# A transformer kernel's prologue on one core: keys and values of batch 0 multiplied around the query products, the context loaded ahead of the query weights, and rows of ones written beside the norm

## The chip, the cores and the metric

One core of a Trainium2 chip. Its engines run side by side, each in the order of its own instructions, and wait for one another by semaphores: TensorE (PE in the profile) multiplies, VectorE (DVE) and ScalarE (ACT) work on vectors, GpSimd (POOL) is a slower vector engine, SyncE (SP) issues transfers from and to memory. Matrix products land in eight banks of PSUM. The metric is the time of one execution on the device in microseconds (us), the median of several.

## What is computed

Four layers over x (8 batches x 56 tokens x 128), each added to x with a gate: cross attention to a context of 1500 tokens per batch (16 heads of 8), a mixture of 8 experts, a second cross attention (16 heads of 64, one key head), and a quantized feed-forward part with a convolution. The change touches the start of the first one only:

```
z = layernorm(x)
q = z @ Wq.T + bq            # 16 heads of 8
k = ctx @ Wk.T + bk          # 1500 keys per batch
v = ctx @ Wv.T + bv
attn = softmax(q k^T / sqrt(8)); out = attn v
```

## The kernel before

Queries and keys are split into two bf16 parts, high and low, so that bf16 products keep enough digits. The softmax needs each query's largest score first: the "M" products multiply high queries and high keys of a batch (7 row tiles of 128 queries and heads x 3 chunks of 500 keys, 21 products) into bank 0 or 1 in turn, and VectorE reduces each to a maximum per row (L715). Two banks mean that product c waits until reduction c-2 is done.

In the steady state each batch's step does scores, exponentials and values, and beside them the keys ("K"), values ("V") and maxima ("M") of the next batches. The **prologue** does this for batch 0 with nothing beside it. In the order of the code:

- SP issues the loads of x and an identity, of the query weights wq0 (three pieces, three of bq0, and qmask; semaphore w_in), of the key weights (wkT, bk0; k_in), the context of batch 0 (xT, 750 KB), value weights (v_in), the context of batch 1. Then it waits for the queries of each group g and copies their masked form from QS to QM (L434, semaphores qm0 to qm3), then stacks keys (`stack(0)`, twelve transfers to KS), then fetches batch 2.
- POOL clears parts of wq0 and bq0, computes the norm's reciprocal root (L576 to L581), and then waits for the first M product before it writes the constants: zeros behind the keys (KS_pad), ones in rows 96 to 127 of KS (KS0, 6016 words per row), ones among the values (VS0), a tile of ones.
- VectorE clears QM (L684), takes the norm's statistics, writes z (L679, four pieces) and casts the identity to bf16 (L687). Then for each of four query groups g it writes the low part (L890) and three masked copies (L893); then three low parts of the keys (L695), then the 21 reductions (L715) and their maximum (L721), then three low parts of batch 1's keys.
- ScalarE copies zT (L1185), writes each group's high part (L1198) and its first masked copy (`mask`, L1190), then the keys' high parts (L1130), the values (L1136, L1138), batch 1's high parts.
- TensorE transposes z (L1303), multiplies the four query groups (L1486, two passes each), keys c0 to c2 of batch 0 (L1323, two passes each), and then M products (L1341), with the values V (L1330, eight products each) behind M products 4, 6 and 8 and the keys of batch 1 behind 11, 14 and 17. Keys and values of batch 0 share banks 5 to 7, so V k waits for the low part of K k. The first scores (L1373) wait for all of it.

Of the kernel before, what the change touches and what calls it, by code (L numbers as in the profile page):

```python
# [30 lines left out]
CH, NCH = 500, 3  # L31
# [157 lines left out]
def build(nc, t, out):  # L189
    ctx = ExitStack()  # L190
    with ctx:
# [215 lines left out]
        def _(sp):  # L407
# [3 lines left out]

            load(x[:], t["x"].rearrange("(n b) s d -> (b s) n d", b=2), x_in, "x_in")
            load(ident[:], t["c_ident"], x_in, "x_in")
            for r in range(3):
                load(wq0[:, :, r, :], t["wqT"].rearrange("d (g n) -> d g n", g=4), w_in, "w_in")
                load(bq0[32 * r:32 * r + 32, :], t["L0_xattn_bq"].rearrange("(g p) -> p g", p=32), w_in, "w_in")
            load(qmask[:], t["c_qmask"], w_in, "w_in")
            load(wkT[:], t["wkT"], k_in, "k_in")
            load(bk0[:], t["L0_xattn_bk"].rearrange("(p o) -> p o", o=1), k_in, "k_in")

# [1 line left out]
                sp.dma_start(xT[:, b % 2], t["ctxT"][b]).then_inc(A0[f"ctx_in{b % 2}"], 16)  # L422

            fetch(0)
            load(wvT[:], t["wvT"], v_in, "v_in")
            load(mmask1[:], t["c_mmask1"], v_in, "v_in")
            fetch(1)
# [127 lines left out]
        @block.gpsimd  # L555
        def _(pool):

            def put(name, dst, value):

                nc.gpsimd.memset(dst, value).then_inc(fill, 1)  # L560
                filled[name] = max(filled.values(), default=0) + 1
                pool.wait_ge(fill, filled[name])

            put("wq0", wq0[:, :, 3, :], 0.0)
            put("bq0", bq0[96:128, :], 0.0)
            put("half", powers[:, 0], -0.5)
            put("three_halves", powers[:, 1], 1.5)

            def estimate_rstd(var, r, tmp, n, width, done):

                p = slice(0, n)
                def step(ins):
                    ins.then_inc(done[0], 1)
                    done[1] += 1
                    need(pool, done[0], done[1])
                step(nc.gpsimd.tensor_tensor(r, var, powers[p, 0, 0:width], ALU.pow))  # L576
                step(nc.gpsimd.tensor_tensor(tmp, var, r, ALU.mult))
                step(nc.gpsimd.tensor_tensor(tmp, tmp, r, ALU.mult))
                step(nc.gpsimd.tensor_tensor(tmp, tmp, powers[p, 0, 0:width], ALU.mult))
                step(nc.gpsimd.tensor_tensor(tmp, tmp, powers[p, 1, 0:width], ALU.add))  # L580
                return nc.gpsimd.tensor_tensor(r, r, tmp, ALU.mult)  # L581

            token_steps = [E["rstd_step"], 0]

            def token_rstd(k):

                row = [sm1[0:RT, i, :] for i in range(5)]
                pool.wait_ge(E["var_ready"], k + 1)
                estimate_rstd(row[2], row[4], row[3], RT, NTT, token_steps).then_inc(E["rstd_ready"], 1)
                pool.wait_ge(E["rstd_ready"], k + 1)  # L590

            def context_rstd(b, par):

                need(pool, A1["stats_v"], STATS * (b + 1))
                estimate_rstd(st_work[0:KT, par, 2, :], stb[0:KT, b, :], st_work[0:KT, par, 3, :], KT, NT, [A1["rstd"], 6 * b])\
                    .then_inc(A1["rstd"], 1)
                need(pool, A1["rstd"], 6 * (b + 1))

            def sum_tiles(s, first, end):

                for t_ in range(first, end):
                    add_tile(nc.gpsimd, pool, A1, s, 0, t_)
                    if t_ in ADDED_BY_POOL:
                        add_tile(nc.gpsimd, pool, A1, s, 1, t_)
                need(pool, A1["sum0"], (NT - 1) * s + end - 1)

            def max_rows(A, b):

                pool.wait_ge(A["max_final"], b + 1)
                need(pool, A["max_row"], 2 * b)  # L610
                nc.gpsimd.tensor_tensor(MB[:], mx[:][..., None].broadcast_to([128, L0.tiles, 32]),  # L611
                                        mmask1[:][:, None, :].broadcast_to([128, L0.tiles, 32]), ALU.mult)\
                    .then_inc(A["max_block"], 1)

            token_rstd(0)

            pool.wait_ge(A0["max_scores"], 1)
            put("KS_pad", KS[0:96, :, :, NK:NK_PAD], 0.0)
            put("KS0", KS[96:128].rearrange("p a g n -> p (a g n)").bitcast(fp32), WORD_OF_ONES)
            put("VS0", values_[:].rearrange("p (m n) -> p m n", n=40)[:, :, 24:32], 1.0)  # L620
            put("ones", ones[:], 1.0)
            pool.wait_ge(v_in, counts["v_in"])
            for b in range(B):
                max_rows(A0, b)
            context_rstd(0, 0)
            context_rstd(1, 1)
            token_rstd(1)

            pool.wait_ge(E["z_ready"], 2)
            for b in range(3):  # L630
                put("KS1", low_keys(b)[64:128].bitcast(fp32), WORD_OF_ONES)
            context_rstd(2, 0)
            pool.wait_ge(E["expert_added"], 1)
            put("QB1", QB[96:128].rearrange("p b n -> p (b n)").bitcast(fp32), 0.0)
            for b in range(3, B):
                context_rstd(b, b % 2)
            token_rstd(2)
            max_rows(A1, 0)

            for s in range(B):  # L640
                sum_tiles(s, 1, MAX_ROWS_TILE)
                if s + 1 < B:
                    max_rows(A1, s + 1)
                sum_tiles(s, MAX_ROWS_TILE, NT)
            token_rstd(3)
# [3 lines left out]
        def _(v):  # L649
# [234 lines left out]
                    for kind, c, b, bk, _ in items:  # L884
                        item(A, L, kind, c, bk, b, b)

            v.wait_ge(w_in, counts["w_in"])
            for g in range(4):
                v.wait_ge(E["q0_hi"], g + 1)
                link(nc.vector.scalar_tensor_tensor(q0(g)[32:64, :], q0_bank[g][32:64, 0:TOK], bq0[32:64, g:g + 1],  # L890
                                                    q0(g)[32:64, :], ALU.add, ALU.subtract), "q0_lo")
                for j in (1, 2, 3):
                    last = nc.vector.tensor_scalar(stacked_queries(g, j), q0(g).rearrange("p (b q) -> p b q", b=B),  # L893
                                                   qmask[:, j:j + 1], None, ALU.mult)
                signal(last, "q0_stacked")
            for c in range(NCH):
                item(A0, L0, "K", c, K0_BANK[c], 0, 0)
            for c in range(L0.nmax):
                item(A0, L0, "M", c, None, 0, 0)
            for c in range(NCH):  # L900
                item(A0, L0, "K", c, K1_BANK[c], 1, 1)
# [208 lines left out]
        def _(a):  # L1110
            def done(ins, key):
                ins.then_inc(E[key], 1)
# [66 lines left out]
            def prepare(A, L, places):  # L1179
                for items in places:  # L1180
                    for kind, c, b, bk, _ in items:
                        item(A, L, kind, c, bk, b, b)

            a.wait_ge(E["tok_tr"], 1)
            done(nc.scalar.copy(zT[:], bank[2][:, 0:TOK]), "zT_ready")  # L1185
            a.wait_ge(w_in, counts["w_in"])
            a.wait_ge(fill, filled["bq0"])
            def mask(g):
# [4 lines left out]
            for g in range(4):  # L1193
                a.wait_ge(E["q0_proj"], g + 1)
                if g >= 2:
                    a.wait_ge(E["q0_stacked"], g - 1)
                    a.wait_ge(E["q0_masked"], g - 1)
                done(nc.scalar.activation(q0(g), q0_bank[g][:, 0:TOK], ACT.Identity, bias=bq0[:, g:g + 1]), "q0_hi")  # L1198
                if g >= 1:
                    mask(g - 1)  # L1200
            mask(3)
            a.wait_ge(k_in, counts["k_in"])
            for c in range(NCH):
                item(A0, L0, "K", c, K0_BANK[c], 0, 0)
            for c in range(NCH):
                item(A0, L0, "V", c, V0_BANK[c], 0, 0)
            for c in range(NCH):
# [89 lines left out]
        def _(pe):  # L1297
# [179 lines left out]
                        item(A, L, kind, c, bk, after, b, b)  # L1477

            pe.wait_ge(x_in, counts["x_in"])
            pe.wait_ge(E["z_ready"], 1)  # L1480
            done(tokens_transposed(z, bank[2]), "tok_tr")
            pe.wait_ge(w_in, counts["w_in"])
            pe.wait_ge(fill, filled["bq0"])
            pe.wait_ge(E["zT_ready"], 1)
            for g in range(4):
                done(nc.tensor.matmul(q0_bank[g][:, 0:TOK], wq0[:, g].rearrange("p r n -> p (r n)"), zT[:],  # L1486
                                      start=True, stop=True), "q0_proj")
            pe.wait_ge(k_in, counts["k_in"])
            for c in range(NCH):
                item(A0, L0, "K", c, K0_BANK[c], None, 0, 0)  # L1490
            pe.wait_ge(E["q0_lo"], 2)
            for c in range(L0.nmax):
                if c % NCH == 0:
                    for g in range(min((128 * (c // NCH + 1) - 1) // 224, 3) + 1):
                        pe.wait_ge(E[f"qm{g}"], 16)
                item(A0, L0, "M", c, None, None, 0, 0)
                if c in (4, 6, 8):
                    k = (c - 4) // 2
                    if k == 0:
                        pe.wait_ge(v_in, counts["v_in"])  # L1500
                    item(A0, L0, "V", k, V0_BANK[k], ("K", k, 0), 0, 0)
                elif c in (11, 14, 17):
                    k = (c - 11) // 3
                    pe.wait_ge(E["q0_lo"], 4)
                    item(A0, L0, "K", k, K1_BANK[k], None, 1, 1)
            pe.wait_ge(E["identb_ready"], 1)
# [201 lines left out]
```

## Time and profile before

| what | value |
|---|---|
| median of 3 runs | 637.71 us (637.36 to 637.94) |
| profiled execution | 637.63 us, its span 635.9 us |
| busy share of the span | PE 86%, DVE 71%, ACT 49%, POOL 33% |
| first scores of the first attention step | 41.92 us |

Busy shares are means over the whole span; what the change can be worth is read from the first 42 us. PEclk is the clock granted to TensorE as a share of its full 2.4 GHz, so 0.50 is 1.2 GHz. A row of the timeline merges neighbouring instructions of one kind (x4 is four of them), and its second number spans all of them.

### The profile page before, as it was taken

The page shows a single profiled execution, that of the slowest core. Times are in us where ns is not written, and L with a number is a line of the kernel's source. Part 1 is how long each engine was busy: PE and PEld are TensorE (multiplying, and loading weights), DVE is VectorE, ACT ScalarE, POOL GpSimd, SP SyncE. Part 2 cuts the span into 40 slices and gives each one's busy share as a digit, 9 for nine tenths or more (in the row PEclk, how much of TensorE's full clock was granted, in tenths as well). Part 3 has the DMA queues.
Part 4 walks back from the last instruction along what each step waited for, and adds up shares of the span by engine and source line. Part 5 has one row for each costly group of instructions (what it writes and reads, how often), then busy time and mean ns, then how long its engine had stood idle before and what let it go on. Part 6 is the DMA issues. An engine that isn't in the chain of part 4 may idle for free.

```text
span 635.9 us, 11794 instructions
## 1 busy us (share of the span) xinstructions
PE 545.7 (86%) x4378; PEld 318.1 (50%) x4378; DVE 452.9 (71%) x1000; ACT 313.2 (49%) x638; POOL 209.4 (33%) x232
## 2 busy tenths in 40 slices
PE   3779899999998939999697999999999999879443
PEld 1425566576657735778643435354444443325322
DVE  4877778877872684655576788888888797844465
ACT  2435666777777424541255365555546465523032
POOL 1300000000000422444103556767676747852100
PEclk9789999999999968999688999999999999979975
DMA  5431413654667233135100101010200000000000
GB/s 137 102 87 36 129 54 76 189 126 121 176 170 195 79 102 77 36 79 101 49 12 1 49 13 49 14 49 13 61 2 13 1 13 1 2 0 1 0 0 15
DMA packets 40480, 38.62 MB, mean 61 GB/s; under 512 B 16768, under 2 KB 32488, under 8 KB 40424
## 3 DMA queue, kind: packets, MB, share of 16 engines
q1 hardware_dynamic: 40424, 37.87, 22.8%
q8 instruction: 35, 0.57, 0.4%
q14 instruction: 21, 0.17, 0.1%
HBM read 26.42 MB, written 0.23 MB: 42 GB/s over the span
## 4 chain that ended last, share of the span: by engine, by line
PE 73%; DVE 16%; issue 5%; ACT 4%; POOL 1%; DVEq 0%; ACTq 0%; POOLq 0%
PE bank L1408 12%; PE bank L1341 10%; PE bank L1378 6%; PE bank L1330 6%; PE bank L1396 6%; DVE mxc L715 5%; PE bank L1380 5%; PE bank L1373 4%; PE bank L1545 4%; PE bank L1563 4%; PE bank L1323 3%; PE bank L1605 2%; ACT P L1163 2%; PE bank L1641 1%; PE bank L1590 1%
## 5 line engine op out<-in xcount | busy, mean ns | idle before, releaser
L715 DVE TENSOR_REDUCE mxc<-bank 128x1 f32<-128x500 f32 x336 | 214.0, 668 | 73.5 <-PE bank L1341 70.9
L1163 ACT ACTIVATE P<-bank 125x448 f32<-125x448 f32 x240 | 122.4, 546 | 59.3 <-PE bank L1380 36.5
L393 POOL TENSOR_TENSOR partial<-w,partial 125x448 f32<-125x448 f32 x72 | 84.9, 1203 | 15.0 <-ACT w L1163 12.2
L611 POOL TENSOR_TENSOR MB<-mx,mmask 128x224 bf16<-128x224 f32 x16 | 9.6, 599 | 226.8 <-DVE mx L721 193.5
L1378 PE MATMUL bank<-QS,KS 128*128 128x448 bf16 x192 | 69.0, 359 | 0.9 <-ACT QB L1144 0.9
L1373 PE MATMUL bank<-QS,KS 128*128 128x224 bf16 x384 | 65.5, 263 | 3.7 <-ACT P L1163 1.9
L1380 PE MATMUL bank<-QB,KS 128*128 128x448 bf16 x192 | 68.3, 356 | 0.0
L1341 PE MATMUL bank<-KS,QS 128*128 128x500 bf16 x168 | 62.7, 383 | 4.3 <-DVE mxc L715 4.2
L1163 ACT ACTIVATE w<-bank 125x448 f32<-125x448 f32 x96 | 49.5, 545 | 33.8 <-PE bank L1380 32.7
L393 POOL TENSOR_TENSOR partial<-P,partial 125x448 f32<-125x448 f32 x40 | 50.3, 1267 | 9.4 <-ACT P L1163 8.4
L1373 PEld LDWEIGHTS bank<-QS,KS 128*128 128x128 bf16 x384 | 32.5, 99 | 27.9 <-ACT P L1163 9.5
L1408 PE MATMUL bank<-P,values 125*64 125x448 f32 x192 | 43.1, 556 | 0.0
L1408 PE MATMUL bank<-w,values 125*64 125x448 f32 x192 | 42.3, 548 | 0.0
L1378 PEld LDWEIGHTS bank<-QS,KS 128*128 128x128 bf16 x192 | 19.0, 99 | 43.7 <-issue 21.8
L1341 PE MATMUL bank<-halves,QB 128*128 128x500 bf16 x84 | 31.6, 392 | 8.8 <-DVE mxc L715 6.3
L1396 PE MATMUL bank<-P,values 125*32 125x168 f32 (+1 forms) x1152 | 38.6, 263 | 0.0
L576 POOL TENSOR_TENSOR stb<-partial,powers 125x12 f32<-125x12 f32 x8 | 18.1, 2267 | 52.4 <-DVE partial L798 52.3
L1341 PE MATMUL bank<-partial,QB 128*128 128x500 bf16 x84 | 31.4, 388 | 4.1 <-DVE mxc L715 4.0
L1396 PEld LDWEIGHTS bank<-P,values 125*32 125x32 f32 x1152 | 29.6, 109 | 9.9 <-ACT P L1163 3.4
L1236 ACT ACTIVATE O<-bank,b 128x448 f32<-128x448 f32 x32 | 20.3, 633 | 26.2 <-PE bank L1563 24.0
L758 DVE RECIPROCAL rsum<-bank 128x112 f32<-128x112 f32 x32 | 26.5, 839 | 6.7 <-PE bank L1419 6.6
L1341 PEld LDWEIGHTS bank<-KS,QS 128*128 128x128 bf16 x168 | 16.2, 98 | 29.8 <-DVE mxc L715 18.5
(211 smaller groups left out, 915.3 us busy)
## 6 DMA issues: line engine op xcount, KB each, us to landing
xT<-in_ctxT SPq DMA_DIRECT2D x16, 750.0 KB, 4.3
KS<-halves SPq DMA_DIRECT2D x48, 93.8 KB, 2.7
KS<-partial SPq DMA_DIRECT2D x32, 93.8 KB, 2.4
ctxN<-in_ctx SPq DMA_DIRECT2D x4, 750.0 KB
QS<-in_ctx SPq DMA_DIRECT2D x4, 750.0 KB
w<-in_L_ffn_w SPq DMA_DIRECT2D x2, 1024.0 KB
KS<-O SPq DMA_DIRECT2D x16, 93.8 KB, 2.2
KS<-KS SPq DMA_DIRECT2D x8, 187.5 KB, 2.5
```

What stands on the lines that cost most here:

```text
L393: unit.tensor_tensor(SP[:, half, :], a, other, ALU.add).then_inc(A[f"sum{half}"], 1)
L715: nc.vector.tensor_reduce(mxc[:, rt * NCH + j:rt * NCH + j + 1], bank[(c + par) % 2][:, 0:CH], AX.X, ALU.max)\
L758: nc.vector.reciprocal(rsum[:, cols], bank[7][:, cols]).then_inc(A1["sum_rec"], 1)
L1163: nc.scalar.activation(probabilities(L, k), score_bank[k % RING_S][0:KT, 0:HALF], ACT.Exp, scale=scale)\
L1330: last = nc.tensor.matmul(side_bank(bk, kind, par)[0:KT, k * 128:k * 128 + 128], xT[:, par, kk:kk + KT], wvT[:] if kind == "V" else wkv[:] ...
L1341: nc.tensor.matmul(bank[(c + par) % 2][:, 0:CH], (QM if L.n == 0 else QS)[:, bass.ds(b, 1), rows].rearrange("p o n -> p (o n)"), khi[par][ ...
L1373: last = nc.tensor.matmul(dst[:, j * 224:j * 224 + 224], KS[:, par, g, keys], QS[:, bass.ds(b, 1), g * 224:g * 224 + 224].rearrange("p o n ...
L1378: nc.tensor.matmul(dst[:, 0:HALF], main_keys(b)[:, keys], QS[:, bass.ds(b, 1), cols].rearrange("p o n -> p (o n)"), start=True, stop=False)
L1380: last = nc.tensor.matmul(dst[:, 0:HALF], low_keys(b)[:, keys], QB[:, bass.ds(b, 1), cols].rearrange("p o n -> p (o n)"), start=False, sto ...
L1396: last = nc.tensor.matmul(acc_bank[par][32 * g:32 * g + 32, lo:lo + n_], VS0[:, par, t_, g, first:first + 32], probabilities(L, 2 * t_ + h ...
L1408: last = nc.tensor.matmul(acc_bank[par][rows, 0:n_], KV[:, 1 + b % 3, t_, :], p, start=(t_ == 0), stop=(t_ == NT - 1), tile_position=(0, L ...
L1545: last = nc.tensor.matmul(bank[6][0:RT, i * 128:i * 128 + 128], hT[:, e % 2, c, i * RT:i * RT + RT], w2[:, e, c, :], start=(i == 0 and c = ...
```

## The change

SP loads the key weights and the context of batch 0 ahead of the query weights. TensorE multiplies keys c0 ahead of the transposes of z, c1 behind them, c2 behind the first query group, and all values ahead of the M products; batch 1's keys stand behind M products 10, 13 and 16. ScalarE and VectorE follow that order; VectorE puts the masked copies of group 3 behind the third reduction. POOL writes KS_pad, KS0 and the tile of ones right behind the norm; only VS0 still waits for the first M product.

```diff
@@ SP @@
             load(x[:], t["x"].rearrange("(n b) s d -> (b s) n d", b=2), x_in, "x_in")
             load(ident[:], t["c_ident"], x_in, "x_in")
+            load(wkT[:], t["wkT"], k_in, "k_in")
+            load(bk0[:], t["L0_xattn_bk"].rearrange("(p o) -> p o", o=1), k_in, "k_in")
+            ...
+            fetch(0)
             for r in range(3):
                 load(wq0[:, :, r, :], ...)
                 load(bq0[32 * r:32 * r + 32, :], ...)
             load(qmask[:], t["c_qmask"], w_in, "w_in")
-            load(wkT[:], t["wkT"], k_in, "k_in")
-            load(bk0[:], t["L0_xattn_bk"].rearrange("(p o) -> p o", o=1), k_in, "k_in")
-            ...
-            fetch(0)
@@ POOL @@
             token_rstd(0)
-            pool.wait_ge(A0["max_scores"], 1)
             put("KS_pad", KS[0:96, :, :, NK:NK_PAD], 0.0)
             put("KS0", KS[96:128].rearrange("p a g n -> p (a g n)").bitcast(fp32), WORD_OF_ONES)
+            put("ones", ones[:], 1.0)
+            pool.wait_ge(A0["max_scores"], 1)
             put("VS0", values_[:].rearrange("p (m n) -> p m n", n=40)[:, :, 24:32], 1.0)
-            put("ones", ones[:], 1.0)
@@ VectorE @@
-            v.wait_ge(w_in, counts["w_in"])
-            for g in range(4):
+            def stack_queries(g):
                 (one L890, three L893, as before)
-            for c in range(NCH):
+            v.wait_ge(k_in, counts["k_in"])
+            for c in range(2):
                 item(A0, L0, "K", c, K0_BANK[c], 0, 0)
+            v.wait_ge(w_in, counts["w_in"])
+            stack_queries(0)
+            item(A0, L0, "K", 2, K0_BANK[2], 0, 0)
+            stack_queries(1)
+            stack_queries(2)
             for c in range(L0.nmax):
+                if c == NCH:
+                    stack_queries(3)
                 item(A0, L0, "M", c, None, 0, 0)
@@ ScalarE @@
+            a.wait_ge(k_in, counts["k_in"])
+            item(A0, L0, "K", 0, K0_BANK[0], 0, 0)
             a.wait_ge(E["tok_tr"], 1)
             done(nc.scalar.copy(zT[:], bank[2][:, 0:TOK]), "zT_ready")
+            item(A0, L0, "K", 1, K0_BANK[1], 0, 0)
...
                 done(nc.scalar.activation(q0(g), q0_bank[g][:, 0:TOK], ACT.Identity, bias=bq0[:, g:g + 1]), "q0_hi")
-                if g >= 1:
+                if g == 0:
+                    item(A0, L0, "K", 2, K0_BANK[2], 0, 0)
+                else:
                     mask(g - 1)
             mask(3)
-            a.wait_ge(k_in, counts["k_in"])
-            for c in range(NCH):
-                item(A0, L0, "K", c, K0_BANK[c], 0, 0)
@@ TensorE @@
             pe.wait_ge(x_in, counts["x_in"])
+            pe.wait_ge(k_in, counts["k_in"])
+            item(A0, L0, "K", 0, K0_BANK[0], None, 0, 0)
             pe.wait_ge(E["z_ready"], 1)
             done(tokens_transposed(z, bank[2]), "tok_tr")
+            item(A0, L0, "K", 1, K0_BANK[1], None, 0, 0)
...
             for g in range(4):
                 done(nc.tensor.matmul(q0_bank[g][:, 0:TOK], ...), "q0_proj")
-            pe.wait_ge(k_in, counts["k_in"])
-            for c in range(NCH):
-                item(A0, L0, "K", c, K0_BANK[c], None, 0, 0)
+                if g == 0:
+                    item(A0, L0, "K", 2, K0_BANK[2], None, 0, 0)
+            pe.wait_ge(v_in, counts["v_in"])
+            for k in range(NCH):
+                item(A0, L0, "V", k, V0_BANK[k], ("K", k, 0), 0, 0)
             pe.wait_ge(E["q0_lo"], 2)
             for c in range(L0.nmax):
                 ...
                 item(A0, L0, "M", c, None, None, 0, 0)
-                if c in (4, 6, 8):
-                    k = (c - 4) // 2
-                    if k == 0:
-                        pe.wait_ge(v_in, counts["v_in"])
-                    item(A0, L0, "V", k, V0_BANK[k], ("K", k, 0), 0, 0)
-                elif c in (11, 14, 17):
-                    k = (c - 11) // 3
+                if c in (10, 13, 16):
+                    k = (c - 10) // 3
                     pe.wait_ge(E["q0_lo"], 4)
                     item(A0, L0, "K", k, K1_BANK[k], None, 1, 1)
```

## Rows read from the trace of the kernel before

**Rows 1.** First line of the page.
```profile
span 635.9 us, 11794 instructions
```

**Rows 2.** Timeline, 0 to 24 us: start, length, engine, line, output<-inputs, count [idle before].
```profile
5.57 0.43 SPq L409 DMA_DIRECT2D qmask<-in_c_qmask x1
...
8.29 0.20 POOL L581 TENSOR_TENSOR sm<-sm 112x4 f32<-112x4 f32 x1
...
8.60 1.11 DVE L679 TENSOR_SCALAR z<-x,sm 112x128 f32<-112x128 f32 x4 [2.66 <-POOL sm L581]
9.75 0.23 DVE L687 CAST identb<-ident 128x128 bf16<-128x128 f32 x1
...
14.25 0.68 DVE L890 SCALAR_TENSOR_TENSOR O<-bank,bq,O 32x448 bf16<-32x448 f32 x1 [4.27 <-ACT O L1198]
...
16.25 2.68 PE L1323 MATMUL bank<-xT,wkT 128*128 128x500 f32 x6
...
19.68 0.83 DVE L893 TENSOR_SCALAR QS<-O,qmask 128x448 bf16<-128x448 bf16 x3
...
20.94 2.03 DVE L695 SCALAR_TENSOR_TENSOR halves<-bank,bk,halves 128x500 bf16<-128x500 f32 x3 [0.44 <-ACT halves L1130]
...
21.05 1.00 PE L1341 MATMUL bank<-halves,QB 128*128 128x500 bf16 x2 [2.12 <-ACT halves L1130]
```

**Rows 3.** The chain of waits, 20 to 42 us: start, length, what.
```profile
25.59 1.71 PE bank L1330 x8
```

**Rows 4.** Timeline of VectorE, 20 to 42 us.
```profile
22.89 3.42 DVE L715 TENSOR_REDUCE mxc<-bank 128x1 f32<-128x500 f32 x5
27.75 1.26 DVE L715 TENSOR_REDUCE mxc<-bank 128x1 f32<-128x500 f32 x2 [1.44 <-PE bank L1341]
29.48 3.14 DVE L715 TENSOR_REDUCE mxc<-bank 128x1 f32<-128x500 f32 x5 [0.47 <-PE bank L1341]
32.98 1.85 DVE L715 TENSOR_REDUCE mxc<-bank 128x1 f32<-128x500 f32 x3 [0.36 <-PE bank L1341]
...
39.28 0.17 DVE L721 TENSOR_REDUCE mx<-mxc 128x7 f32<-128x21 f32 x1
```

**Rows 5.** Busy time by stretch: stretch, length, each engine, then PEclk, DMA share, GB/s.
```profile
21.80:25.10 3.30, 1.54 (x4) 0.32 (x4) 3.19 (x6) 0.24 (x1) 3.30 (x1) 0.50 0.36 83
25.20:28.50 3.30, 3.30 (x14) 2.85 (x14) 1.81 (x4) 0.65 (x2) 2.58 (x3) 0.50 0.64 149
28.80:31.90 3.10, 2.71 (x18) 1.91 (x18) 2.60 (x5) 1.29 (x4) 0.00 (x0) 1.00 0.75 159
...
42.30:45.60 3.30, 3.30 (x13) 1.27 (x11) 2.01 (x4) 1.96 (x4) 0.00 (x0) 0.51 0.64 147
```

**Rows 6.** Timeline, 24 to 50 us: POOL's write of ones into KS.
```profile
21.73 5.11 POOL L560 MEMSET KS<- 32x6016 f32 x1
```

**Rows 7.** Timeline, 253 to 259 us (expert stage): POOL and VectorE.
```profile
254.55 3.08 POOL L560 MEMSET QB<- 32x3584 f32 x1 [7.28 <-DVE moe L964]
...
256.42 1.25 DVE L797 TENSOR_SCALAR partial<-partial 125x12 f32<-125x12 f32 x1
```

**Rows 8.** Instructions of single lines: ns shortest/median/longest, first and last start, shapes.
```profile
L797 DVE TENSOR_SCALAR partial<-partial x8: 174/174/1251, 210.3 to 293.8; 125x12 f32<-125x12 f32 x8
...
L1341 PE MATMUL bank<-halves,QB x21: 371/384/626, 21.1 to 38.1; 128*128 128x500 bf16 x21
...
L679 DVE TENSOR_SCALAR z<-x,sm x16: 338/343/347, 8.6 to 603.6; 112x128 f32<-112x128 f32 x16
...
L1062 DVE TENSOR_SCALAR moe<-z,sm x4: 279/279/286, 606.5 to 607.1; 112x128 f32<-112x128 f32 x4
```

**Rows 9.** Transfers issued in 0 to 50 us: count, KB each, median us from issue to landing.
```profile
xT<-in_ctxT SPq DMA_DIRECT2D x3, 750.0 KB, 4.6
...
QB<-QS SPq DMA_DIRECT2D x4, 112.0 KB, 2.4
...
wq<-in_wqT SPq DMA_DIRECT2D x3, 64.0 KB, 2.4
```

More of the change, by code:

```diff
@@ L413, in _ @@
             load(ident[:], t["c_ident"], x_in, "x_in")
[L414 to L417, printed above, removed]
             load(wkT[:], t["wkT"], k_in, "k_in")
@@ L424, in _ @@
             fetch(0)
+            for r in range(3):
+                load(wq0[:, :, r, :], t["wqT"].rearrange("d (g n) -> d g n", g=4), w_in, "w_in")
+                load(bq0[32 * r:32 * r + 32, :], t["L0_xattn_bq"].rearrange("(g p) -> p g", p=32), w_in, "w_in")
+            load(qmask[:], t["c_qmask"], w_in, "w_in")
             load(wvT[:], t["wvT"], v_in, "v_in")
```

## The prediction

> **What bounds the kernel now.** I first read the page. Its profiled execution took 637.63 us around a span of 635.9 us [rows 1], 0.08 us under the median of the runs, 637.71; the 1.7 us outside the span I leave alone. Under 0.2% (1.3 us) this measurement can't tell from no change. The change touches only the first 42 us, where nothing waits for a clock time: what is gained before the first attention step is gained at the end.
>
> Then I read the timeline of the prologue and the chain of waits beside it, which runs over VectorE but for the value and key products that it waits for [rows 3]. z ends at 9.71 us, the transposes, zT and the first query product follow, and q0's first low part starts at 14.25; four groups of one L890 and three L893 last to 20.51. VectorE waits 0.44 us for the high part of the keys, subtracts three low parts (20.94 to 22.97), and begins the 21 reductions of L715, though TensorE had the first two of their products ready at 22.05 [rows 2]. They end at 39.28, where 0.17 us of L721 begin [rows 4]. In this stretch VectorE stands idle for 3.0 us, every time for TensorE: 1.44 us behind the first value product, 0.47 behind the second, 0.36 behind each of the three key products of batch 1 (the last two repeat the row at 32.98) [rows 4]. The first is dear because the granted clock is 0.50 from 21.8 to 28.5; it had fallen after TensorE stood idle from 18.93 to 21.05 and then did two products, and it rose once the value products filled it [rows 2, 5].
>
> **The change on VectorE's chain.** Low parts c0 and c1 of batch 0 go ahead of the queries, c2 behind group 0, group 3 behind three reductions; values are multiplied before the reductions begin. No instruction is added: the same four L890, twelve L893, three L695 and 21 L715 run in another order. Were VectorE fed from z on, it would have 4.3 us (9.98 to 14.25 is idle now) in which two L695 fit.
>
> It isn't fed, by what POOL now does. Its norm ends at 8.49 us; the writes of ones no longer wait for a score, so the small one starts at about 8.55 and the big one (5.11 us, 32 x 6016) at 8.73, to end at 13.84 [rows 2, 6]. VectorE's L687, a cast from SBUF to SBUF, comes at 9.75. In the expert stage an L797 of 12 columns, 174 ns as a rule, lasts 1.25 us, from 256.42 to 257.67, while POOL's write of QB ends at 257.63 [rows 7, 8]: it was held until that write was done. I therefore let the cast end at 13.9 instead of 9.98. Everything behind it on VectorE waits: c0, c1, q0's low part. Not all operations are held: three L695 ran beside the big write today (20.94 to 22.97) at their usual pace [rows 2, 6], so the bound from below is nothing. By the Trainium skill, "SBUF — State Buffer", section "SBUF: two separate sides", VectorE's two-port modes and GpSimd exclude one another for a whole instruction; the L797 row agrees.
>
> From 13.9: c0 and c1 2 x 0.68 (2.03 for three), 15.25. The query is there: behind c1's key product (two passes, 0.85 us at full clock, as six take 2.68 with their ends [rows 2], 1.7 at half) the first projection ends by 14.3 and its high part by 14.95. Group 0, 1.57 (6.26 for four): 16.8. c2, 0.68: 17.5. Groups 1 and 2: 20.6. Three reductions, 1.9: 22.5. Group 3: 24.1. Eighteen reductions at 0.637 (13.4 us over 21, the rows' lengths added, three groups of 1.85 among them): 35.6. The three waits behind the keys of batch 1, 1.08, stay: 36.65. The waits behind the values, 1.91, and the 0.44 are gone. Against 39.28 that is 2.6 us.
>
> **What can be late.** The first product needs group 0 copied into QM by SP: group 0's mask by ScalarE is behind q0's second high part, about 17.0, and the copy lands in 2.4 us [rows 9], 19.4, before VectorE wants it at 20.6. Value products c0 to c2 need low parts c0 to c2; the last may start at 17.5 and, eight products that took 1.71 on the chain at half clock [rows 3], is some 0.9 us long at full, so it hides in front of that copy. Group 3's delay sends SP's fourth copy, and stack(0) queued behind it, to about 24.3, where today stack(0) waits for the third low part at 22.97 [rows 2]; its twelve transfers of 2 to 3 us are for the first scores, more than ten us later. fetch(2) and fetch(1) move by 1.3 us at most, with slack of several. ScalarE's value copies wait for mask(3), 24 us; the values and their banks are wanted again only by R and the first step, behind the reductions.
>
> SP's issues ahead: wkT, bk and xT now stand before wq0. Three more issues of 0.43 to 0.45 us stand before qmask, the last of w_in, which leaves at 7.0 instead of 5.57 [rows 2]; xT is issued at about 2.6 and lands 4.6 later (7.2) [rows 9]. If wq0 queues wholly behind xT it needs 2.4 more, 9.6; ScalarE wants w_in at 12 or later. From below this costs nothing, from above nothing before 12; I take nothing. x itself is in front as before. K c0 runs from about 7.2 to 9, clear of the transposes at 9.86; their clock may rise sooner for it.
>
> **The clock of the reductions.** From 18.6 to 24.8 TensorE now has five M products and waits between them; today it had two behind two us of idleness when the clock fell at 21.8. I expect the fall again near 22, and nothing dense comes until the key product after c=10, at about 28.5. The M products alone did not bring the clock back between 21.8 and 25.1 [rows 5]. A reduction then takes 0.684 (3.42 for five) instead of 0.628 (3.14 for five) [rows 4]: eight such instead of five add 0.2. A key product at half clock takes 0.83 more, and the two M products that VectorE then waits for 0.2 each (371 to 626 ns [rows 8]): 1.2 us. From below none of the three is so, from above all three, 3.6. Today filling TensorE brought the clock back in some 3 us (25.2 to 28.5); so the first at half clock and the others not is what I take, 1.2. Behind the reductions R and the scores find TensorE idle as now; today they run at half clock from 42.3 to 45.6 [rows 5]. Started sooner they may escape: between 0 and 1.7 (half of the 3.3 us in that row); VectorE's reductions pace much of it, so I take 0.3.
>
> Sum: -2.6 + 0.2 + 1.2 - 0.3 = -1.5, so 637.63 - 1.5 = 636.1.
>
> **Rivals.**
> 1. More key products at half clock. For: nothing dense precedes them any longer. Against: each fills TensorE. Two give 637.3, three 638.5.
> 2. The cast isn't held, or the clock stays up. Then q0's first low part starts between 13.7 (projection at full clock) and 15.05 (half), 0.2 to 1.5 us before my 15.25; or the 1.4 of the clock is not paid. 634.7 by either at its best, 633.9 with parts of both. Against the first is L797, against the second the row 21.8 to 25.1.
> 3. Slower: z itself is held by POOL's big write. z's first part starts at 8.60, the write at 8.73; held, z ends at 14.9 instead of 9.71. From z to q0's first low part take 4.5 us, which gives 19.4, 4.2 later than my 15.25: 640.3. It costs from a z later than 10.7 on, and the change turns slower from 12.2. Against it: z's L679 takes 343 ns in all 16 cases, L1062 of the same 112x128 and also from SBUF 279 [rows 8]; L679 isn't in the quick mode that L797's hold goes with. By the Trainium skill, "VectorE: DVE Perf Modes", section "The perf-mode tier table", an fp32 tensor_scalar from SBUF runs at double rate, which would make z such an operation; the 343 ns speak against it for this form, with its two scalars per row.
> 4. Query weights behind xT come after 12: each us late is one on the chain once q0's high part passes 15.2. Little speaks for it, as worked out.
>
> **How the numbers follow.** Forecast with its own range 635.4 to 637.0: 0.42. Rival 1: 0.20. Rival 2: 0.22. Rival 3: 0.08. Rival 4 and slower by several small things: 0.08. Faster by over 0.2%: all of rival 2 and seven tenths of the forecast, 0.52. Within 0.2%: the rest of the forecast, rival 1 and some of the last, 0.34. Slower: 0.14. The range goes from 633.9 (rival 2) to 638.5 (rival 1 at its worst), which leaves out 0.16.
>
> **What would show it.** L687 about 4 us long, ending with POOL's big write near 13.9; z unchanged at 343 ns; L890 first at 15.2; L715 first at 20.6 and three of them before the last L890; idle before the reductions only behind the three key products, one of them over 1 us, with a granted clock of 0.50 around it; L721 near 38.0 instead of 39.28; first scores near 40.5. The prediction is wrong if z is long, if L687 is short, if M waits for the copy into QM, or if the clock is at 0.50 beyond 33 us.

## The result and the profile after

The changed kernel took 642.96 us (median of 7 runs, 641.59 to 644.03) where the kernel before took 637.75 beside it: a ratio of 1.007, 95% interval 1.005 to 1.009 (the ratio weighs every run; the two medians alone give 1.008). It is slower, by 5.2 us between the medians. The forecast was 636.1, faster; the range ended at 638.5. Single executions of one kernel lie 3 to 4 us apart here (before: 636.83 to 640.13 in all its runs), so the traces, which tell where the time lies, are read first and the medians second.

The first line of the page of the changed kernel answers to [rows 1]; 6.4 us more than the execution profiled before. The execution profiled here was the slowest of the seven, 644.03 us, so the trace has a little more to explain than the medians.

```profile
span 642.3 us, 11794 instructions
```

The timeline of the changed kernel, 0 to 24 us, answers to [rows 2] (start, length, engine, line, output<-inputs, count, [idle before <- releaser]). Its L-numbers above 890 are shifted: L1139 is L1130 before, L1210 is L1198, L1352 is L1341.

```profile
8.29 0.20 POOL L581 TENSOR_TENSOR sm<-sm 112x4 f32<-112x4 f32 x1
...
8.55 5.28 POOL L560 MEMSET KS<- 96x32 bf16 x2
8.60 5.89 DVE L679 TENSOR_SCALAR z<-x,sm 112x128 f32<-112x128 f32 x4 [2.67 <-POOL sm L581]
9.46 1.28 ACT L1139 ACT_TABLE_LOAD   x1 [9.46 <-PE bank L1334]
...
14.52 0.23 DVE L687 CAST identb<-ident 128x128 bf16<-128x128 f32 x1
...
19.39 0.68 DVE L890 SCALAR_TENSOR_TENSOR O<-bank,bq,O 32x448 bf16<-32x448 f32 x1 [0.66 <-ACT O L1210]
```

z takes 5.89 us instead of 1.11 and ends at 14.49 instead of 9.71, 0.66 behind POOL's write, which ends at 13.83. The first of its four operations lasts 5.31 us alone. Everything behind z is later: q0's first low part starts at 19.39 instead of 14.25. The cast, which the forecast had held, comes after the write and takes its 0.23.

VectorE from 24 us on (its timeline, with POOL's row of the same timeline) answers to [rows 4].

```profile
24.02 1.43 DVE L893 TENSOR_SCALAR QS<-O,qmask 128x448 bf16<-128x448 bf16 x3
...
24.58 0.74 POOL L560 MEMSET values<- 125x768 f32 x1 [10.45 <-PE bank L1352]
25.48 1.85 DVE L715 TENSOR_REDUCE mxc<-bank 128x1 f32<-128x500 f32 x3
...
28.93 5.45 DVE L715 TENSOR_REDUCE mxc<-bank 128x1 f32<-128x500 f32 x8
...
35.61 1.85 DVE L715 TENSOR_REDUCE mxc<-bank 128x1 f32<-128x500 f32 x3 [1.22 <-PE bank L1352]
...
37.81 1.85 DVE L715 TENSOR_REDUCE mxc<-bank 128x1 f32<-128x500 f32 x3 [0.36 <-PE bank L1352]
...
40.02 2.44 DVE L715 TENSOR_REDUCE mxc<-bank 128x1 f32<-128x500 f32 x4 [0.36 <-PE bank L1352]
...
42.49 0.17 DVE L721 TENSOR_REDUCE mx<-mxc 128x7 f32<-128x21 f32 x1
```

The waits behind the values are gone, as worked out, and the first key product of batch 1 costs 1.22 instead of 0.36. It ran at half clock, as the busy time by stretch shows (PEclk is the third number from the end; [rows 5] before):

```profile
28.80:32.00 3.20, 2.08 (x4) 0.41 (x4) 3.01 (x6) 1.56 (x6) 0.00 (x0) 0.50 0.42 96
32.00:35.40 3.40, 3.18 (x6) 1.11 (x6) 2.27 (x4) 0.03 (x1) 0.00 (x0) 0.52 0.63 144
35.60:39.00 3.40, 2.27 (x8) 0.99 (x8) 3.04 (x6) 1.12 (x2) 0.00 (x0) 1.00 0.78 155
```

And there is a small second hold: POOL's write into the values, 24.58 to 25.32, makes the three L893 beside it 1.43 us long instead of 0.83. From the first low part to L721 pass 23.1 us, against 25.0 before: the new order does save 1.9 us here. But q0's first low part starts 5.1 us late: 4.8 by the hold of z, the rest because the second key product now stands between the transposes and the query. Together 3.2, which is what the first scores show (45.12 instead of 41.92).

The other 3.2 us of the span come later. POOL's write of each batch's maxima (L611) marks the steps: in the changed kernel it is 3.2 us late for every batch of both attentions up to the one at 487.64 (484.42 before), and 4.2 late from the next (518.12, 513.94 before). Then 1.2 more between 544.7 and 605.7, and 1.0 in the quantized part. In these last two TensorE spent more time at half clock: granted clock 0.70 in the changed kernel's 557 to 574 us, 0.80 in 553 to 570 before, and 0.60 in 608 to 625 against 0.70 in 604 to 621. How much time a span spends at half clock differs between executions of one kernel: those of the kernel before with a mean granted clock of 0.941 took 636.83 to 637.28 us, those with 0.928 took 639.61 to 639.97. So these 2.2 us go with the clock; that the change caused them is not shown.

### The profile page after: what moved, and what is told of

Read it like the earlier page. It is cut to its first block, busy times and chain, and to the rows that moved or that the text cites. A ratio compares the mean times of both kernels' runs of the same rounds, so it can differ in the third digit from the quotient of the medians.

```text
span 642.3 us, 11794 instructions
## 1 busy us (share of the span) xinstructions
PE 549.7 (86%) x4378; PEld 318.3 (50%) x4378; DVE 458.9 (71%) x1000; ACT 313.4 (49%) x638; POOL 209.7 (33%) x232
## 3 DMA queue, kind: packets, MB, share of 16 engines
q1 hardware_dynamic: 40424, 37.87, 22.7%
## 4 chain that ended last, share of the span: by engine, by line
PE 72%; DVE 18%; issue 5%; ACT 4%; POOL 1%; DVEq 0%; ACTq 0%; POOLq 0%
PE bank L1419 12%; PE bank L1352 10%; DVE mxc L715 6%; PE bank L1389 6%; PE bank L1407 5%; PE bank L1341 5%; PE bank L1391 5%; PE bank L1556 4%; PE bank L1384 4%; PE bank L1574 4%; PE bank L1334 3%; PE bank L1616 2%; ACT P L1172 2%; PE bank L1652 1%; DVE z L679 1%
## 5 line engine op out<-in xcount | busy, mean ns | idle before, releaser
L611 POOL TENSOR_TENSOR MB<-mx,mmask 128x224 bf16<-128x224 f32 x16 | 9.5, 596 | 232.6 <-DVE mx L721 199.3
L1352 PE MATMUL bank<-KS,QS 128*128 128x500 bf16 x168 | 62.9, 384 | 4.9 <-DVE mxc L715 4.7
L1352 PE MATMUL bank<-halves,QB 128*128 128x500 bf16 x84 | 31.8, 393 | 9.0 <-DVE mxc L715 8.6
L1352 PE MATMUL bank<-partial,QB 128*128 128x500 bf16 x84 | 31.5, 389 | 4.0 <-DVE mxc L715 3.8
L1334 PE MATMUL bank<-xT,wkT 128*128 128x500 f32 x48 | 27.4, 656 | 7.4 <-DMA xT<-in_ctxT 7.4
L1352 PEld LDWEIGHTS bank<-KS,QS 128*128 128x128 bf16 x168 | 16.2, 98 | 31.0 <-DVE mxc L715 19.9
```

The source lines that it names most:

```text
L1334: nc.tensor.matmul(side_bank(bk, kind, par)[:, 0:CH], wkT[:], xT[:, par, c * CH:c * CH + CH], start=True, stop=True).then_inc(A["kproj"], 1)
L1352: nc.tensor.matmul(bank[(c + par) % 2][:, 0:CH], (QM if L.n == 0 else QS)[:, bass.ds(b, 1), rows].rearrange("p o n -> p (o n)"), khi[par][ ...
```

## The experiments

The fourth column says when L721 closes the reductions of batch 0 (39.28 before, 42.49 in the changed kernel), the fifth how long the step of the second attention is from POOL's sixth write of maxima to its seventh (29.5 us before, 30.5 in the changed kernel), both in the profiled execution. Ratios are to the kernel before, run beside each (637.78 to 637.96 us).

| kernel | median us | ratio, 95% | L721 at | step |
|---|---|---|---|---|
| late writes | 637.41 | 0.999 (0.9976 to 1.0004) | 36.26 | 30.5 |
| POOL as before | 640.14 | 1.0028 (1.0009 to 1.0048) | 39.87 | 30.5 |
| before, POOL's part only | 643.54 | 1.0089 (1.0067 to 1.0111) | 43.61 | 29.5 |
| late writes, zT first | 636.98 | 0.9986 (0.9973 to 0.9999) | 37.34 | 30.5 |
| late writes, one wait less | 637.51 | 0.9978 (0.9961 to 0.9996) | 37.05 | 29.5 |
| z with two inputs | 638.78 | 1.0004 (0.999 to 1.0019) | 37.31 | 30.5 |
| the same, cast late | 638.61 | 1.0002 (0.9987 to 1.0016) | 37.97 | 30.5 |
| late writes, values among | 636.82 | 0.9977 (0.9961 to 0.9992) | 36.66 | 30.5 |
| the same, one wait less | 636.09 | 0.9964 (0.9951 to 0.9978) | 37.19 | 29.5 |
| the same, zT first | 635.28 | 0.9951 (0.9932 to 0.997) | 37.70 | 29.5 |
| the write in eight | 639.26 | 1.0012 (0.9996 to 1.0027) | 38.99 | 30.5 |

**Is it POOL's writes?** Two kernels take them out of the change in two ways, one puts them alone into the kernel before.

```diff
late writes:
             token_rstd(0)
+            pool.wait_ge(E["q0_stacked"], 4)
             put("KS_pad", ...)
             put("KS0", ...)
+            put("VS0", ...)
             put("ones", ones[:], 1.0)
-            pool.wait_ge(A0["max_scores"], 1)
-            put("VS0", ...)
```

> The change, with all of POOL's writes of constants behind the fourth group of masked query copies. Theory H (POOL's big write holds z's four operations, and nothing else of the change costs): z ends at 9.7 us again, L893 keep 333 ns, first scores at 38 to 40 us, time 634 to 636.5. Theory O (the new order of loads, keys and values costs by itself): z ends at 9.7, yet the first scores stay at 42 us or later and the time at 638 or more.

POOL's block as in the kernel before, in the changed kernel:

> The change, with POOL's block as in the kernel before: all writes behind the first M product. Theory H: the first M product now comes while masked copies are still to do, so the write holds one of the L893 for up to 5 us; the time lies 2 to 5 us above the kernel with late writes. Theory O: L893 keep 333 ns and the time is that of the kernel with late writes.

POOL's part of the diff alone, in the kernel before:

> The kernel before, with only POOL's part of the change: the writes beside z. Theory H: one L679 takes 5.3 us, z ends at 14.5 instead of 9.7, and the whole is 4.5 to 5.5 us slower than before: 642 to 643.5. Theory O: no slower than before by more than 1 us.

The holds that theory H names are seen in all three. With late writes z ends at 9.73, L721 comes at 36.26, 3.0 us sooner than before, and the first scores at 38.89:

```profile
8.61 1.12 DVE L679 TENSOR_SCALAR z<-x,sm 112x128 f32<-112x128 f32 x4 [2.68 <-POOL sm L581]
...
29.37 1.85 DVE L715 TENSOR_REDUCE mxc<-bank 128x1 f32<-128x500 f32 x3 [1.14 <-PE bank L1352]
...
36.26 0.17 DVE L721 TENSOR_REDUCE mx<-mxc 128x7 f32<-128x21 f32 x1
```

POOL's part alone makes the kernel before 5.6 us slower, 643.54, just over the 643.5 at which theory H's range ended. Its z:

```profile
8.61 5.89 DVE L679 TENSOR_SCALAR z<-x,sm 112x128 f32<-112x128 f32 x4 [2.67 <-POOL sm L581]
```

Where the writes begin at the first M product, as they always did, the new order has masked copies beside them: in that kernel's list of L893 (ns shortest/median/longest) one of twelve takes 2558 ns.

```profile
L893 DVE TENSOR_SCALAR QS<-O,qmask x12: 330/335/2558, 15.1 to 25.8; 128x448 bf16<-128x448 bf16 x12
```

So with POOL's block left as it was the change would have cost about 2 us too (640.14). What theory H did not foresee is the time of late writes: 637.41, not 634 to 636.5. Of 3.0 us gained ahead of the first scores 0.6 is left between the medians.

**What is held?** First z is written with a second input from SBUF, and then the cast is moved as well, behind the last masked copies. The first edit is for this norm alone (`mean` and `rstd` stand for the two columns of sm1):

```diff
                 for i in range(NTT):
+                    if k == 0:
+                        last = nc.vector.scalar_tensor_tensor(dst[:, i, :], src[:, i, :], mean,
+                                                              rstd.broadcast_to([RT, 128]), ALU.subtract, ALU.mult)
+                        continue
                     last = nc.vector.tensor_scalar(dst[:, i, :], src[:, i, :], mean, rstd, ALU.subtract, ALU.mult)
```

> The change with its early writes; only z's four operations are written as scalar_tensor_tensor, the second scale as a broadcast second input, same arithmetic. Theory M (what is held is an operation of one input from SBUF to SBUF, run at double rate): z ends at 9.8 to 10 us beside the write, the cast L687 behind it is held and ends at 13.9, q0's first low part starts at 15 to 15.5; 4 to 5 us faster than the changed kernel. Theory A (any VectorE operation out of SBUF is held): z ends at 14.5 again and the time stays at 643.

> As z with two inputs, and the cast L687 behind the last masked copies. Theory M: nothing of VectorE is held, q0's first low part starts at 13.7 to 14.8, 0.5 to 1.5 us earlier than with the cast in its place, and the first scores come when they do with late writes, 38.5 to 40 us. Theory A: as the changed kernel.

The timeline of z with two inputs (L680 is z, L692 the cast; the write is POOL's as in the changed kernel):

```profile
8.54 5.29 POOL L560 MEMSET KS<- 96x32 bf16 x2
8.59 1.14 DVE L680 SCALAR_TENSOR_TENSOR z<-x,sm 112x128 f32<-112x128 f32 x4 [2.66 <-POOL sm L581]
...
9.77 4.15 DVE L692 CAST identb<-ident 128x128 bf16<-128x128 f32 x1
```

and, from its timeline of VectorE, what follows the cast (L700 is the low part of a key chunk, L895 that of a query group):

```profile
11.68 2.30 DVE L700 SCALAR_TENSOR_TENSOR halves<-bank,bk,halves 128x500 bf16<-128x500 f32 x2
14.35 0.68 DVE L895 SCALAR_TENSOR_TENSOR O<-bank,bq,O 32x448 bf16<-32x448 f32 x1 [0.37 <-ACT O L1215]
```

Theory M: the same data, from and to the same SBUF, beside the same write, and z isn't held, while the cast is, for 4.15 us until 13.92. The time falls by 4.2 us to 638.78. One of its numbers was wrong, and with it a step of the forecast. q0's first low part started at 14.35, not at 15 to 15.5. The two L700 did not wait for their turn behind the held cast. Their records start at 11.68 and end at 13.98, one of 2237 ns and one of the usual 740, where after 13.92 they would have needed 1.4 us more. The second begins at 13.24 and takes its usual time, just as in the kernel with the cast moved, where nothing is held. So work with one input from PSUM and one from SBUF went on behind a held cast. Moving the cast therefore gave nothing (first low part at 14.84, 638.61 us): the query's high part was the later of the two anyway. Its first scores came at 40.81, later than the 38.5 to 40 expected.

The write cut into eight:

```diff
-            put("KS0", KS[96:128]....bitcast(fp32), WORD_OF_ONES)
+            for piece in range(8):
+                put("KS0", KS[96:128]....bitcast(fp32)[:, piece * 752:piece * 752 + 752], WORD_OF_ONES)
```

> The change with its early writes, the big one cut into eight of some 0.65 us. If an operation of z is held for one instruction of POOL and gets its turn at the end of it, z's four operations wait for three or four pieces and z ends at 11.3 to 12.3 us instead of 14.5, 2 to 3 us faster than the changed kernel: 640 to 641. If the held operation gets no turn until POOL has no more writes, z ends at 14.5 and the time stays at 643.

```profile
8.56 6.41 POOL L560 MEMSET KS<- 96x32 bf16 x9
8.61 1.81 DVE L680 TENSOR_SCALAR z<-x,sm 112x128 f32<-112x128 f32 x4 [2.68 <-POOL sm L581]
...
10.45 0.71 DVE L688 CAST identb<-ident 128x128 bf16<-128x128 f32 x1
```

The hold lasts one instruction of POOL. z ends at 10.42, sooner than the 11.3 to 12.3 expected, and the time is 639.26, under the 640 to 641. The four operations of z take 641 to 928 ns each instead of 343, but they overlap, so all of z takes 1.81 us, 0.7 more than unheld. 3.7 us of the loss are gone without moving anything.

**Where do the late 3 us go?** In the step that became 0.96 us longer, the changed kernel's timeline has

```profile
487.33 0.17 DVE L721 TENSOR_REDUCE mx<-mxc 128x7 f32<-128x21 f32 x1
487.64 0.56 POOL L611 TENSOR_TENSOR MB<-mx,mmask 128x224 bf16<-128x224 f32 x1 [5.07 <-issue]
487.76 0.72 DVE L730 TENSOR_TENSOR values<-values 125x256 bf16<-125x256 f32 x1 [0.26 <-issue]
488.16 2.79 POOL L393 TENSOR_TENSOR partial<-P,partial 125x448 f32<-125x448 f32 x2
488.40 1.56 DVE L393 TENSOR_TENSOR partial<-P,partial 125x448 f32<-125x448 f32 x1
```

where the kernel before has

```profile
484.12 0.17 DVE L721 TENSOR_REDUCE mx<-mxc 128x7 f32<-128x21 f32 x1
484.21 0.42 DVE L730 TENSOR_TENSOR values<-values 125x256 bf16<-125x256 f32 x1
484.42 0.62 POOL L611 TENSOR_TENSOR MB<-mx,mmask 128x224 bf16<-128x224 f32 x1 [5.07 <-issue]
484.65 0.87 DVE L393 TENSOR_TENSOR partial<-P,partial 125x448 f32<-125x448 f32 x1
485.01 3.21 POOL L393 TENSOR_TENSOR partial<-P,partial 125x448 f32<-125x448 f32 x2
```

VectorE pauses for 0.26 us without anything that it waited for, POOL's L611 starts ahead of its L730 instead of behind, and then the additions of both engines meet in the other order; VectorE's takes 1.56 instead of 0.87. The program of VectorE is one instruction longer in the changed kernel, the wait for the key weights. The kernel with POOL's part alone, whose VectorE program is that of before, has no such pause although it is later still (5.8 us). So the wait was taken out of late writes:

```diff
-            v.wait_ge(k_in, counts["k_in"])
             for c in range(2):
                 item(A0, L0, "K", c, K0_BANK[c], 0, 0)
```

> Late writes, and VectorE's wait for the key weights left out (it waits for ScalarE's high part, which waited for them), so that VectorE's program has one instruction less, as many as before. In the changed kernel and with late writes, one L730 of the second attention starts 0.26 us late with nothing in the profile that it waited for, POOL's addition takes its place, and the step becomes 0.96 us longer. Theory F (the pause belongs to a place in VectorE's instruction stream): with one instruction less the pause moves, the step from the sixth to the seventh maximum takes 29.5 us as before, and the time is 0.5 to 1.2 us below late writes. Theory C (the earlier or later start of the stage makes it): the step stays at 30.5 us.

The step is 29.5 us again and the list of L730 has no pause. The same edit on the kernel with values among the M products gave 29.5 again (below). Of all thirteen kernels the five without that instruction have 29.5, the eight with it 30.5. That is what theory F forecast, and not what theory C did. No run put another instruction in the place of this wait, so that the count matters, and not the wait itself, is argued; nor does anything in the profile name the pause. The medians of the first pair don't show the gain (637.51 against 637.41, where 0.5 to 1.2 less was expected; the ratios, 0.9978 and 0.999, have intervals that overlap), those of the second do (636.09 against 636.82).

**The clock in front of batch 1's keys, and ScalarE's table load.**

```diff
values among: late writes, and TensorE has V k behind M products 4, 6, 8 and keys behind 11, 14, 17, as before
zT first (ScalarE):
-            a.wait_ge(k_in, counts["k_in"])
-            item(A0, L0, "K", 0, K0_BANK[0], 0, 0)
             a.wait_ge(E["tok_tr"], 1)
             done(nc.scalar.copy(zT[:], bank[2][:, 0:TOK]), "zT_ready")
+            a.wait_ge(k_in, counts["k_in"])
+            item(A0, L0, "K", 0, K0_BANK[0], 0, 0)
```

> Late writes, with the values behind M products 4, 6 and 8 and batch 1's keys behind 11, 14 and 17, as in the kernel before. Theory V (values ahead of the M products take 1.9 us of waits away, and cost one key product at half clock): without it the first scores come 0.5 to 1.5 us later than with late writes. Theory N (the clock takes it all back): first scores at the same time or earlier.

> As the kernel with late writes, and ScalarE copies zT before it takes the high part of keys c0. In the changed kernel ScalarE's table load (1.28 us) came at 9.46 us in front of the keys' high part. If that delays zT once z is punctual, this kernel has its first query product about 0.5 us sooner and is 0 to 1 us faster than with late writes alone; under theory O too.

The first value wait of the kernel with values among, and its end:

```profile
26.86 3.14 DVE L715 TENSOR_REDUCE mxc<-bank 128x1 f32<-128x500 f32 x5 [0.41 <-PE bank L1352]
...
36.66 0.17 DVE L721 TENSOR_REDUCE mx<-mxc 128x7 f32<-128x21 f32 x1
```

Neither theory on the values holds cleanly. First scores came at 39.29 with the values among, 38.89 with late writes; but there the query had also started a us later (first low part 14.83 and 13.85). From the first low part to L721 pass 21.8 us with the values among and 22.4 with them in front. With the values among, the waits before L721 are 0.41 behind the values and 0.36 three times, with them in front 1.14 and 0.36 twice. So that part of the change, the largest term of my sum, is worth nothing here: one value product costs 0.41 and the two others nothing, and behind them the first key product finds the full clock again. In the last kernel below the first value product fell into half clock and cost 1.23, as 1.44 before. Over all six kernels with late writes the stretch is 21.8, 22.4 and 22.9 with the values among, 22.4, 22.7 and 22.7 with them in front. With zT first the table load is gone from 9.46 and zT is copied at 10.82 instead of 11.31, but the first query product began at 12.28, not half a us sooner than the 12.07 of late writes, and took 1.53 instead of 0.92, so the first low part came at 14.66 instead of 13.85. (The six products behind it take 2.42, so 0.8 for such a pair; in the changed kernel the first pair took 1.49. PEclk reads 1.00 there in both.) 0.4 us between the medians is less than this can tell.

**A version faster than both** puts together late writes, values among, one wait less, and then zT first.

> Late writes, values among the M products, and VectorE's one wait less. Theory F: the 0.26 us pause leaves the L730 that it delayed, the step between the sixth and seventh maximum of the second attention takes 29.5 us instead of 30.5, and the time is 0.5 to 1.2 us below values among alone: near 636. Theory C: as values among alone.

> As the one before, with zT copied ahead of the high part of keys c0, so that no table load stands in front of zT: first scores 0 to 0.5 us earlier, the time 0 to 0.5 us lower, near 635.8. It is my candidate for a kernel faster than both. If the clock takes the gain back, it equals the one before within 0.3 us.

636.09 and 635.28 against 637.78 for the kernel before: 0.36% and 0.49% faster, both intervals clear of 1. What zT first adds is not shown: the two intervals overlap, and the first scores came at 40.37 against 39.82, where 0 to 0.5 us earlier was expected. VectorE's timeline in the last one:

```profile
8.61 1.12 DVE L679 TENSOR_SCALAR z<-x,sm 112x128 f32<-112x128 f32 x4 [2.67 <-POOL sm L581]
...
14.83 0.68 DVE L890 SCALAR_TENSOR_TENSOR O<-bank,bq,O 32x448 bf16<-32x448 f32 x1 [0.86 <-ACT O L1209]
...
27.90 3.15 DVE L715 TENSOR_REDUCE mxc<-bank 128x1 f32<-128x500 f32 x5 [1.23 <-PE bank L1351]
...
37.70 0.17 DVE L721 TENSOR_REDUCE mx<-mxc 128x7 f32<-128x21 f32 x1
```

L721 is 1.6 us sooner than before and the median 2.5 lower; the 1.23 us wait, the first value product at half clock, is still there.

## Why the prediction was wrong

- **The step that failed** is the one that took z out of the hold: "L679 takes 343 ns ... L679 isn't in the quick mode that L797's hold goes with". Held, z ended at 14.49, q0's first low part started 4.1 us after the forecast's 15.25, and the kernel took 642.96. Rival 3, given 0.08, is the mechanism that happened. Its 19.4 for the first low part (19.39 measured) is partly luck, as two misses of 0.4 cancel: z ended at 14.49 and not 14.9, and the way from there took 4.9 us, with a key product in it, and not 4.5. Its 640.3 is 2.7 under the median. The evidence was misread. Among VectorE's lines a cast of 128 columns takes 226 ns, L1062 and L806 with one scalar per row 279 and 280, L679 with two 343: the 64 ns between L1062 and L679 are explained by one such scalar more. (The lines differ in more than that, and no run varied the number alone.) Written with two inputs z takes 344 ns as well, and is not held: two forms of equal length, one held and one not. The length of an operation was no measure of whether it is held.
- **The rule of the Trainium skill was set aside, and the hold bears it out.** By the Trainium skill, "VectorE: DVE Perf Modes", section "The perf-mode tier table", an fp32 tensor_scalar from SBUF runs at double rate. The trace agrees as far as the hold goes, for z was held (5.31 us) and its two-input form was not; the rate itself can't be read from 343 ns against 344.
- **z began before the big write** (8.60 and 8.72), and that did not save even its first operation: POOL's small write had begun at 8.55, the big one behind it went ahead, and z's first operation ended at 13.91.
- **"I therefore let the cast end at 13.9"** was right to 0.02 us where z wasn't held. **"Everything behind it on VectorE waits"** was not: the low parts of c0 and c1 ended at 13.98 instead of 15.25. In the changed kernel the cast came after the write and cost nothing.
- **2.6 us from the new order**: with the hold away, L721 came at 36.26, 3.0 sooner than before, though a key product at half clock is included; the forecast, with the cast held, had near 38.0. From the first low part to L721 it is 2.6 (25.0 and 22.4). Two of the three low parts of the keys are now ahead of that stretch (the three took 1.95 from start to start, the one left takes 0.77), the wait of 0.44 is gone, and the waits for TensorE are 1.86 instead of 2.99: 2.7 together. But the values in front did not earn it: with them among the M products the waits are 1.49 and the stretch takes 21.8.
- **The clock**: one of three key products at half clock, with a wait of 1.08 to 1.40 instead of 0.36; I had 1.2 for its excess, 0.7 to 1.0 is measured. It was the first of the three every time (with the write in eight the second waited 0.59 too). Right in kind. But the granted clock was still 0.52 from 32.0 to 35.4 in the changed kernel, past the 33 us named as a sign of being wrong; the chain was some 4 us late by then.
- **"What is gained before the first attention step is gained at the end"** failed too. Late writes gained 3.0 us and kept 0.6; the changed kernel lost 3.2 and ended 5.2 (medians) behind. One us of either is the pause in VectorE's stream. The rest goes with the clock. At the same mean granted clock of the span, 0.928, executions of the kernel before took 639.61 to 639.97 us and those of late writes 638.42 to 638.53; at 0.936 they took 637.92 to 638.12 and 636.02 to 636.44. So late writes gain 1.3 to 1.7 us at equal clock. Between the medians only 0.6 is left, because 10 of the 21 executions of the kernel before run beside it had 0.938 or 0.941 and none of its own ten had more than 0.936; why is open.
- Loads: xT was there at 7.36, the query weights were never waited for. Rival 4 did not occur. The small hold of L893 by the write into the values (0.6 us) was not foreseen.

## What to carry to other kernels

A write by POOL that seems free belongs beside VectorE operations like those that it did not hold here, with an input from PSUM or with two inputs, not beside a copy, a cast or a scaling from SBUF to SBUF that others wait for; if it can't be moved, cut it into short pieces. When an operation's mode decides, don't read it from the length: change its form and look whether the hold goes. And a change that moves the start of a stage by a few us is judged by the first instruction of the next stage as well as by the total, since later stages answer with a us or two of their own.

## What the runs showed of the hardware

- A hold by POOL lasts one of POOL's instructions: 5.3 us with one write of 5.1, under 1 us with eight of 0.7. An operation that began beside a POOL write of 0.12 us was held through the big one behind it. A low part (one input from PSUM, one from SBUF) went on behind a held cast.
- A tensor_scalar with one per-row scalar took 279 ns and one with two 343, at 128 columns; a cast took 226.
- In every kernel with one more wait in VectorE's stream, VectorE paused for 0.26 us some 480 us later, and that step took 0.96 us more; the five kernels without it had neither. Why is not shown.
- ScalarE's table load, at 0.72 us while zT was its first work, came at 9.46, behind the first key product, once the keys' high part was in front: 1.28 us on ScalarE's path that no line of the diff shows.
